# Gate and up of the experts computed turned, and one minimum that clips both

## The diff under test

Gate and up come out turned, features on partitions and tokens along the columns: blocks of 128 by 128 of the weights are loaded and the token rows are streamed, in four blocks of output. The fp32 turn and its semaphore are gone, so the split takes the gated value from SBUF. Gate and up keep the factor `GUS`, up has 1 added with its bias, and one minimum against two limits clips both; the lower limit of up goes into the multiplication. The gate/up product of a slot stands one half step earlier in TensorE's order, and waits for the clipping two slots before. `QUAD` packs the experts in another order.

```diff
-        CG = ar(0, 2 * E).rearrange("p (b e) -> p b e", b=2)
-        CT = ar(512, 2 * E).rearrange("p (b e) -> p b e", b=2)
-        CU = ar(1024, 2 * E).rearrange("p (b e) -> p b e", b=2)
+        CGU = ar(0, 2 * F).rearrange("p (b e) -> p b e", b=2)
+        CT = ar(1024, 2 * E).rearrange("p (b e) -> p b e", b=2)
...
-        GUP, GTP, YP = [MXB[:, 0], MXB[:, 1]], [NUM, DEN], [WA, WB]
+        GUP, YP = [MXB[:, 0], MXB[:, 1]], [WA, WB]
...
-                act.activation(CT[:, q], CG[:, q], ACT.Tanh, scale=ALPHA / 2).then_inc(s["ctanh_r"], 1)
+                act.activation(CT[:, q], CGU[:, q, 0:E], ACT.Tanh, scale=ALPHA / 2 / GUS).then_inc(s["ctanh_r"], 1)
...
-                act.wait_ge(s["ctg_mm"], n + 1)
-                act.activation(GH[:, q].rearrange("p c t -> p (c t)"), GTP[q][:, 0:E], ACT.Copy)\
+                act.wait_ge(s["cgd_r"], n + 1)
+                act.activation(GH[:, q].rearrange("p c t -> p (c t)"), CGD[:, q], ACT.Copy, scale=1.0 / GUS)\
                     .then_inc(s["cgh_r"], 1)
...
+            for n in range(EARLY):
                 c_tanh(n, n % 2)
-                c_gh(n - 1, (n - 1) % 2)
-                c_y(n - 2, (n - 2) % IN, (n - 2) // IN)
+                if n >= 2:
+                    c_y(n - 2, (n - 2) % IN, (n - 2) // IN)
+                c_gh(n, n % 2)
...
                     c_tanh(t * IN + k, k % 2)
-                    c_gh(t * IN + (k - 1), (k - 1) % 2)
                     c_y(t * IN + (k - 2), (k - 2) % IN, t if k >= 2 else t - 1)
+                    c_gh(t * IN + k, k % 2)
...
             def c_gu(n, k, t, e):
-                q = k % 2
                 pe.wait_ge(XTIN[k], 16 * (t + 1))
-                pe.matmul(GUP[q], selector(n), BEX[:, 0:F], start=True, stop=False)
-                for c in range(DC):
-                    pe.matmul(GUP[q], XTS[k][:, c], w_at(e, c * 2 * PW + LOW, F), start=False, stop=False)
-                    pe.matmul(GUP[q], XTS[k][:, c], w_at(e, c * 2 * PW, F), start=False, stop=False)
-                for c in range(DC):
-                    mm = pe.matmul(GUP[q], XTS[k][:, 2 + c], w_at(e, c * 2 * PW, F), start=False,
-                                   stop=(c == DC - 1))
+                if not isinstance(n, int) or n >= 2:
+                    pe.wait_ge(s["cg_r"], n - 1)
+                for f in range(F // P):
+                    o = GUP[k % 2][:, f * P:(f + 1) * P]
+                    pe.matmul(o, BEX[:, f * P:(f + 1) * P], selector(n), start=True, stop=False)
+                    for c in range(DC):
+                        at = c * 2 * PW + f * P
+                        pe.matmul(o, w_at(e, at + LOW, P), XTS[k][:, c], start=False, stop=False)
+                        pe.matmul(o, w_at(e, at, P), XTS[k][:, c], start=False, stop=False)
+                        mm = pe.matmul(o, w_at(e, at, P), XTS[k][:, 2 + c], start=False, stop=(c == DC - 1))
                 mm.then_inc(s["cgu_mm"], 1)
-
-            def c_tg(n, q):
-                pe.wait_ge(s["cgd_r"], n + 1)
-                for c in range(DC):
-                    mm = pe.transpose(GTP[q][:, c * P:(c + 1) * P], CGD[:, q, c * P:(c + 1) * P], ID32[:, :])
-                mm.then_inc(s["ctg_mm"], 1)
...
             c_gu(0, 0, 0, expert(0))
             c_gu(1, 1, 0, expert(1))
             s2_out(GROUPS - 1, SC)
-            c_tg(0, 0)
-            c_gu(2, 2, 0, expert(2))
 
             def steps(n, t, k, u):
 
                 four = pe.value_load(QUAD[0:1, ds(t, 1)], min_val=0, max_val=NEXP ** 4 - 1)
-                c_tg(n + 1, 1)
+                c_gu(n + 2, (k + 2) % IN, u + (k + 2) // IN, four // NEXP ** 2 % NEXP)
                 c_down(n, 0, four % NEXP)
-                c_gu(n + 3, (k + 3) % IN, u + (k + 3) // IN, four // NEXP ** 2 % NEXP)
-                c_tg(n + 2, 0)
+                c_gu(n + 3, (k + 3) % IN, u + (k + 3) // IN, four // NEXP ** 3)
                 c_down(n + 1, 1, four // NEXP % NEXP)
-                c_gu(n + 4, k, u + 1, four // NEXP ** 3)
...
-                dve.tensor_scalar(br[:, 0:F], br[:, 0:F], GUS / ONE, None, ALU.mult)
+                dve.tensor_scalar(br[:, 0:E], br[:, 0:E], GUS / ONE, None, ALU.mult)
+                dve.tensor_scalar(br[:, E:F], br[:, E:F], 1.0, GUS / ONE, ALU.add, ALU.mult)
+                dve.memset(SMALL[:, 10:11], LIMIT * GUS)
+                dve.memset(SMALL[:, 11:12], (LIMIT + 1.0) * GUS)
...
-                b0, b1 = (0, a1 - 1) if first else (a0 - 1, a1 - 1)
-                c0, c1 = (0, a1 - 2) if first else (a0 - 2, a1 - 2)
+                c0, c1 = (0, a1 - 1) if first else (a0 - 1, a1 - 1)
                 dve.scalar_tensor_tensor(out=PAIR[0:1, P + a0:P + a1], in0=odd[:, a0:a1, 1], scalar=float(NEXP),
-                                         in1=odd[:, a0:a1, 0], op0=ALU.mult, op1=ALU.add)
-                dve.scalar_tensor_tensor(out=PAIR[0:1, P + P // 2 + b0:P + P // 2 + b1], in0=odd[:, b0 + 1:b1 + 1, 0],
-                                         scalar=float(NEXP), in1=odd[:, b0:b1, 1], op0=ALU.mult, op1=ALU.add)\
-                    .then_inc(s["quad_s"], 1)
+                                         in1=odd[:, a0:a1, 0], op0=ALU.mult, op1=ALU.add).then_inc(s["quad_s"], 1)
                 dve.wait_ge(s["quad_s"], at + 2)
-                dve.scalar_tensor_tensor(out=QUAD[0:1, c0:c1], in0=PAIR[0:1, P + P // 2 + c0 + 1:P + P // 2 + c1 + 1],
+                dve.scalar_tensor_tensor(out=QUAD[0:1, c0:c1], in0=PAIR[0:1, P + c0 + 1:P + c1 + 1],
                                          scalar=float(NEXP ** 2), in1=PAIR[0:1, P + c0:P + c1],
                                          op0=ALU.mult, op1=ALU.add).then_inc(s["c_cp"], 1)
...
             def c_gate(n, q):
                 dve.wait_ge(s["cgu_mm"], n + 1)
-                dve.tensor_scalar(CG[:, q], GUP[q][:, 0:E], 1.0 / GUS, LIMIT, ALU.mult, ALU.min)\
+                dve.tensor_tensor(CGU[:, q].rearrange("p (v e) -> p v e", v=2),
+                                  GUP[q].rearrange("p (v e) -> p v e", v=2),
+                                  SMALL[:, 10:12].unsqueeze(2).broadcast_to([P, 2, E]), ALU.min)\
                     .then_inc(s["cg_r"], 1)
-                dve.tensor_scalar(CU[:, q], GUP[q][:, E:F], LIMIT * GUS, -LIMIT * GUS, ALU.min, ALU.max)\
-                    .then_inc(s["cu_r"], 1)
 
             def c_glu(n, q):
                 dve.wait_ge(s["ctanh_r"], n + 1)
-                dve.scalar_tensor_tensor(out=CT[:, q], in0=CT[:, q], scalar=1.0, in1=CG[:, q],
+                dve.scalar_tensor_tensor(out=CT[:, q], in0=CT[:, q], scalar=1.0, in1=CGU[:, q, 0:E],
                                          op0=ALU.add, op1=ALU.mult).then_inc(s["ct1_r"], 1)
                 dve.wait_ge(s["ct1_r"], n + 1)
-                dve.wait_ge(s["cu_r"], n + 1)
-                dve.scalar_tensor_tensor(out=CGD[:, q], in0=CU[:, q], scalar=GUS, in1=CT[:, q],
-                                         op0=ALU.add, op1=ALU.mult).then_inc(s["cgd_r"], 1)
+                dve.scalar_tensor_tensor(out=CGD[:, q], in0=CGU[:, q, E:F], scalar=(1.0 - LIMIT) * GUS, in1=CT[:, q],
+                                         op0=ALU.max, op1=ALU.mult).then_inc(s["cgd_r"], 1)
 
             def c_gl(n, q):
                 dve.wait_ge(s["cgh_r"], n + 1)
-                dve.tensor_tensor(GL[:, q].rearrange("p c t -> p (c t)"), GTP[q][:, 0:E],
-                                  GH[:, q].rearrange("p c t -> p (c t)"), ALU.subtract).then_inc(s["cgl_r"], 1)
+                dve.scalar_tensor_tensor(out=GL[:, q].rearrange("p c t -> p (c t)"), in0=CGD[:, q], scalar=1.0 / GUS,
+                                         in1=GH[:, q].rearrange("p c t -> p (c t)"), op0=ALU.mult,
+                                         op1=ALU.subtract).then_inc(s["cgl_r"], 1)
```

More of the change, by code:

```diff
@@ L318, in build_decoder @@
             rd_r run_s pos_s sl_s slf_s slot_r""".split()
-        names += """c_tab c_tabe c_mm quad_s c_cp eb_r pad_r cgu_mm cg_r cu_r ctanh_r ct1_r cgd_r
-            ctg_mm cgh_r cgl_r cd_mm cy_r nix_r f_s f_w f_r f_p""".split()
+        names += """c_tab c_tabe c_mm quad_s c_cp eb_r pad_r cgu_mm cg_r ctanh_r ct1_r cgd_r
+            cgh_r cgl_r cd_mm cy_r nix_r f_s f_w f_r f_p""".split()
         names += """act_past pool_past dve_past""".split()
@@ L933, in _ @@
                     c_tanh(t * IN + k, k % 2)
-                    c_gh(t * IN + (k - 1), (k - 1) % 2)
                     c_y(t * IN + (k - 2), (k - 2) % IN, t if k >= 2 else t - 1)
+                    c_gh(t * IN + k, k % 2)
             for n in range(NSLOT // IN * IN, NSLOT):
                 c_tanh(n, n % 2)
-                c_gh(n - 1, (n - 1) % 2)
                 c_y(n - 2, (n - 2) % IN, (n - 2) // IN)
-            c_gh(NSLOT - 1, (NSLOT - 1) % 2)
+                c_gh(n, n % 2)
             for n in range(NSLOT - 2, NSLOT):
@@ L1350, in _ @@
                     tables(TAB1_STEPS + TAB2_STEPS, SC[0][:, 0:P], SC[1][0:1, 0:2 * P], SC[1][0:2 * NEXP, 2 * P:3 * P])
-                if t == 6:
```

(7 more changed lines are left out.)

## The program it belongs to

```python
gu = jnp.einsum('th,ehf->tef', xt, Wgu) + bgu[None]
gate = gu[..., ::2]
up = gu[..., 1::2]
gate = jnp.minimum(gate, LIMIT)            # LIMIT = 7.0
up = jnp.clip(up, -LIMIT, LIMIT)
glu = gate * jax.nn.sigmoid(gate * ALPHA)  # ALPHA = 1.702
gated = (up + 1.0) * glu
out_e = jnp.einsum('tef,efh->teh', gated, Wd) + bd[None]
out = jnp.einsum('teh,te->th', out_e, cw)
```

## Baseline

| what | before |
|---|---|
| time, median of 3 (lowest to highest) | 705.46 us (701.73 to 705.81) |
| profiled execution: its time, its span | 704.0 us, 702.2 us |
| busy in the span: PE, DVE, ACT, POOL | 79%, 68%, 47%, 49% |
| stretch 560 to 640 us, 80 us: busy PE, DVE, ACT | 76.4, 57.8, 28.6 us; granted clock 1.00 |
| stretch 440 to 480 us, 40 us: busy PE, DVE | 33.4, 29.3 us; granted clock 1.00 |
| starts of two gate/up matmuls of 512 columns, one after the other | 0.21 to 0.22 us apart |
| starts of two down matmuls of 256 columns | 0.11 us apart |

### One profiled run, no edit

The page is one execution under the profiler, slowest core; times in us unless marked ns, Lnnn a source line. Parts: engine busy times, 40 slices in busy tenths (PEclk is TensorE's granted clock), DMA queues, the critical chain, the costliest instruction groups (busy, mean ns, idle before and its releaser), DMA issues.

```text
span 702.2 us, 12908 instructions
## 1 busy us (share of the span) xinstructions
PE 556.0 (79%) x3216; PEld 297.1 (42%) x3217; DVE 475.2 (68%) x1334; ACT 328.1 (47%) x707; POOL 346.2 (49%) x455
## 2 busy tenths in 40 slices
PE   1896979688787988878888599977789999999810
PEld 0575535233253433434333235544445555555500
DVE  4677556956657574858585747866777777777686
ACT  3852743567675656666664143422233333333331
POOL 4765530625476666576765513445433333333363
PEclk9998989789999797999897779999899999999955
DMA  9812000058001010001010113534654333333397
GB/s 311 295 41 24 0 5 1 1 192 262 1 6 58 4 47 20 30 31 39 24 46 16 62 31 61 92 91 121 160 143 91 83 81 69 82 89 89 104 382 282
DMA packets 93415, 62.61 MB, mean 89 GB/s; under 512 B 68338, under 2 KB 78710, under 8 KB 93240
## 3 DMA queue, kind: packets, MB, share of 16 engines
q1 hardware_dynamic: 85352, 44.12, 23.4%
q0 software_dynamic: 6864, 16.86, 7.3%
q10 hardware_dynamic: 1152, 1.06, 0.5%
HBM read 27.97 MB, written 25.56 MB: 76 GB/s over the span
## 4 chain that ended last, share of the span: by engine, by line
PE 33%; SPq 18%; DVE 17%; issue 12%; ACT 8%; another core or an unknown queue 4%; DMA 3%; POOL 3%; ACTq 0%; DVEq 0%; POOLq 0%
SPq L416 9%; PE bank L1155 8%; SPq L417 4%; PE bank L969 4%; PE bank L1171 4%; SPq L412 3%; ACT AR L803 3%; DVE AR L1560 2%; PE bank L958 2%; DVE X L1881 2%; PE bank L996 2%; PE bank L1185 2%; PE bank L1016 2%; DMA X<-in_x 2%
## 5 line engine op out<-in xcount | busy, mean ns | idle before, releaser
L665 POOL DMA_INDIRECT y_rows<-AR,CST x79 | 78.2, 990 | 151.3 <-ACT AR L904 139.9
L893 ACT ACTIVATE AR<-AR 128x256 f32<-128x256 f32 x79 | 32.9, 417 | 151.0 <-DVE AR L1789 126.1
L543 POOL TENSOR_TENSOR W<-STG,W 128x512 f16<-128x512 f32 (+1 forms) x48 | 55.6, 1160 | 67.7 <-ACT W L706 64.6
L622 POOL DMA_INDIRECT xs_rows<-AR,SLOT x64 | 63.2, 988 | 35.6 <-issue 19.9
L1560 DVE RECIPROCAL AR<-bank 128x512 f32<-128x512 f32 x16 | 53.7, 3356 | 28.0 <-PE bank L1155 26.8
L803 ACT ACTIVATE AR<-bank 104x1024 f32<-104x1024 f32 (+1 forms) x48 | 49.0, 1020 | 45.5 <-remote 25.5
L1548 DVE TENSOR_REDUCE MX<-bank 128x8 f32<-128x616 f32 x64 | 48.8, 793 | 29.1 <-remote 15.9
L1805 DVE TENSOR_TENSOR AR<-bank,AR 128x256 f16<-128x256 f32 x79 | 33.5, 424 | 34.8 <-ACT AR L897 32.8
L1789 DVE TENSOR_SCALAR AR<-bank 128x256 f32<-128x256 f32 x79 | 33.3, 421 | 29.7 <-PE bank L1296 22.8
L1155 PE MATMUL bank<-AR,VCUR 104*32 104x512 f32 (+1 forms) x256 | 41.3, 751 | 14.6 <-issue 8.2
L1303 PE MATMUL bank<-ID,AR 128*128 128x128 f32 x158 | 32.9, 290 | 22.2 <-DVE AR L1800 19.4
(11 more groups left out here) (249 smaller groups left out, 1408.1 us busy)
## 6 DMA issues: line engine op xcount, KB each, us to landing
W<-in_wexp SPq DMA_DIRECT2D x16, 768.0 KB, 5.2
W<-y_rows SPq DMA_DIRECT2D x8, 1024.0 KB, 14.5
X<-in_x SPq DMA_DIRECT2D x4, 1024.0 KB, 11.9
out<-X SPq DMA_DIRECT2D x8, 512.0 KB, 8.4
CST<-in_cst SPq DMA_DIRECT2D x1, 1309.0 KB, 8.4
CST<-xs_rows SPq DMA_DIRECT2D x79, 1.0 KB
y_rows<-AR,CST POOLq DMA_INDIRECT x79
xs_rows<-STG SPq DMA_DIRECT2D x9, 129.0 KB
```

Of the source, the lines that this page charges most:

```text
L543: pool.tensor_tensor(w[:, 1], STG[:, q], w[:, 0], ALU.subtract).then_inc(s["w_split"], 1)
L622: pool.indirect_dma_start(xs_rows, bass.IndirectOffsetOnAxis(ap=SLOT[:, par, k, j:j + 1], axis=0), RB[:, par, j, :], None, bounds_check=XS ...
L665: pool.indirect_dma_start(y_rows, bass.IndirectOffsetOnAxis(ap=NIX[:, k:k + 1], axis=0), CY[:, k, :], None, bounds_check=TOPK * NTOK - 1, ...
```

## On the chip

The edit cost 6.7% of the run time.

The kernel after took 752.15 us (744.41 to 761.43), the one before 702.24 us (696.05 to 705.81), medians of ten runs each. The ratio is 1.067, with a 95% interval of 1.062 to 1.073: slower. The forecast was 745 us in a range of 704 to 775, so sign and range held.

What follows compares the result with a forecast made beforehand. TensorE was taken as nearly full: gate/up at 2.1 to 2.6 us, 0.75 for down and some 0.3 for waits make 3.2 to 3.7 us a slot against 2.86. Over 79 slots, 25 to 60 us more: 745 us, range 704 to 775.

Steps and rivals of the forecast that it cites:

- What bounds the kernel: Late in the kernel, TensorE nearly full at 2.86 us a slot; gate/up waits a little for token rows; VectorE not limiting.
- What is removed: Two fp32 turns a slot, about 0.32 us of TensorE time; latency of turn, wait and eviction mostly covered.
- The streaming: Gate/up's streamed columns stay equal, 1.5 us a slot, plus about 0.06 us per load and matmul of 128 columns.
- The address work: Gate/up needs sixteen computed addresses, not four; 0.12 us per load with one gives 2.6 us at most, 0.09 gives 2.1.
- The rest of the slot: 0.75 us for the down product, some 0.3 for waits and expert's number; a slot takes 3.2 to 3.7 us.
- The total: Over 79 slots, with early slots partly waiting for other things, 25 to 60 us more.
- The other side: Register operations hide behind streaming, turns' 0.32 us saved until token loads limit slots: near 695 us; faster by over 1%: 0.16.

## Looking back

### Why the prediction was right

The main cause: the turned product needs sixteen computed weight addresses a slot in place of four, and between matmuls of 128 columns TensorE's sequencer cannot compute them in time. With the low weights read at the address of the high ones, so eight addresses, the same 28 matmuls and everything else unchanged, the ratio to the kernel before fell from 1.067 to 1.013 (707.0 against 701.8 us); with constant addresses it fell to 0.998.

- **What bounds the kernel.** The prediction took TensorE as nearly full and the token loads as close behind. Right, and closer than its sum used: with the gate/up product put back to seven wide matmuls and all else of the change kept, the kernel took 697.1 us against 701.8 (ratio 0.997, interval 0.991 to 1.002), and TensorE then waited 10.0 us of 80 for token rows at the product's first matmul.
- **What is removed.** It put the two fp32 turns at 0.32 us of TensorE a slot. By their starts they take 0.22 to 0.37 us, 0.26 on average in 597 to 640 us. The run with the wide product prices them, with the VectorE pass and the semaphore, at nothing measurable. It said that VectorE is not the limit, and that held: in 560 to 680 us of the kernel after no wait of TensorE ends on it. It does the same work for a slot as before, 2.01 us against 2.06.
- **The streaming.** It put a load and matmul of 128 columns at 0.06 us. Without address work the starts were 0.056 us apart. The Trainium skill, TensorE: Matmul & The Clock Gate, section Back-to-back issue gap, states 81 ns for N = 128 in a real stream and 131 ns for N = 512. The measurements decide otherwise here: 0.056 us and 0.216 us. In the kernel after, the mean is 0.082 us (2.31 over 28), and it looks like that figure, but the matmuls of 128 columns with constant addresses started 0.056 us apart. Another section of that page, Wait — 56ns, not 53.3ns?, states 55.6 and 215.7 ns, and by that the traces agree.
- **The address work.** It took 0.12 us for a load and matmul with a new address, and for the product 2.6 us at the upper bound, 2.1 at the lower. Measured: 2.12 to 2.53 us, 2.31 on average. The step to a load with a new address is 0.11 to 0.12 us, as it said. The sum stays under 2.6 because a load with an old address follows 0.02 us after the one ahead and not 0.06: three loads with two new addresses take 0.25 us and not 0.30.
- **The rest of the slot, mis-sized.** It put 0.75 us for the down product and 0.3 for waits and the expert's number. Four slots last 14.86 us, of which 9.22 are gate/up and 3.00 would be four down products; 2.64 are left, 0.66 us a slot and not 0.3. The down products, with four computed addresses of their own, took 0.92 and 0.94 us where the next product followed at once, against 0.77 in the run that read the low weights at the address of the high ones; and 0.54 or 1.01 us pass without a matmul between pairs, where the numbers of four experts are read and unpacked. The sequencer's rows fill these gaps (0.30 to 0.46 us for the read alone); no run took the read away. So a slot of the loop takes 3.72 us against 2.86, just above the 3.2 to 3.7 forecast.
- **The total.** 25 to 60 us were forecast, with early slots losing less; the span grew by 46.1 us. The product of the first slot in TensorE's loop starts 7.4 us later than before, and the 46 slots from there to the last lose 0.86 us each, 39.5 us. A loop slot lost more than forecast, and fewer of the 79 slots lost it in full. The two errors offset each other, so that 745 us came this near to 752 is in part luck.
- **The other side.** It gave 695 us for the case that the register operations hid and the token loads limited the slots. This step failed: the run with constant addresses is that case, and it took 708.5 us where the kernel before took 708.7. Even then there would have been no gain: the loads' floor lies at the kernel before, not under it.

### What to carry to other kernels

Count the distinct computed addresses of a product, not only its columns: an address must fit into the streaming of the matmuls that it stands among. Here fourteen matmuls of 256 columns (0.11 us each) hid most of eight addresses (ratio 1.005), and matmuls of 128 columns (0.056 us) hid one in three but not two in three. Where operands sit at an address from a register, let the computed one be the wide, streamed operand, or let several matmuls in a row share it. And price the saving first, by the run that keeps only the removal: here a floor set by another queue had already taken it.

### What the runs showed of the hardware

A register operation lasts 0.046 us in the records and cost more than that once the sequencer was behind: eight addresses fewer took gate/up from 2.31 us to 1.66, 0.08 us each. The read of the experts' numbers at each pair of slots, mostly hidden behind matmuls in the kernel before, stands beside gaps of 0.54 and 1.01 us in the kernel after. What in the sequencer takes the time beyond 0.046 us is open.
